# One transformer layer with ternary feed-forward weights: scores grouped, the transition's evictions reordered, the last pair's operands in freed space

## What was changed

Four things are changed.
- The scores of a pair of banks are computed in one place (128 matmuls, slots 18 and 20). The masks move to slots 3 and 18, behind other 128x128 work, and the transpositions `xnT` go two to a slot into slots 18, 20, 21 and 22.
- At the transition from attention to feed-forward, ScalarE takes all eight groups of transposed values out of PSUM before it takes the first feed-forward product; one more eviction changes places.
- For the last pair, weight tiles 6 to 27 of the down product are loaded by GpSimd into the space of gate and up weights that are no longer needed; the residual rows come into new tiles in that space too, and the transpositions no longer have the previous pair's stores and those loads between them.
- For the last pair, the hidden rows of the first block are rounded and transposed before those of the second, and the second block's scaling moves from GpSimd to VectorE. GpSimd's scaling of the first block stands behind all loads of its queue.

```diff
-XNT_SLOT = {17: (0,), 18: (1,), 19: (2,), 20: (3,), 21: (4, 5), 22: (6, 7)}
+XNT_SLOT = {18: (0, 1), 20: (2, 3), 21: (4, 5), 22: (6, 7)}
 STAT_SLOT = {5: 0, 7: 1, 8: 2, 9: 3}
 APPLY_SLOT = {11: 0, 13: 1, 14: 2, 15: 3}
-SCORE_SLOT = {16: (0, 0), 17: (0, 1), 18: (0, 2), 19: (0, 3), 20: (1, 0), 21: (1, 1), 22: (1, 2), 23: (1, 3)}
+MASK_SLOT = {3: 0, 18: 1}
+SCORE_SLOT = {18: 0, 20: 1}
 SUM_SLOTS = (0, 1, 3, 4, 6, 7, 9, 10, 12, 13, 15, 16, 18, 19, 21, 22)
+QLAST = ((0, 0), (0, 1), (0, 2), (0, 3), (1, 0), (1, 1), (1, 2), (1, 3))
 QORDER = ((0, 0), (0, 1), (1, 0), (0, 2), (0, 3), (1, 1), (1, 2), (1, 3))
...
+        wlast = [wgu[(h - 6) // 7][:, ((h - 6) % 7) * 2048:((h - 6) % 7 + 1) * 2048] for h in range(6, 28)]
+        olast = [at(f"olast{i}", [128, D], F32, (36 + 4 * i) * KB) for i in range(2)]
         xk1 = [at(f"xk1_{i}", [128, D], F16, (144, 14)[i] * KB) for i in range(2)]
...
         def gu_weight(c, o):
+        def q_order(j):
+            return QLAST if j == npair - 1 else QORDER
+        def out_tile(j):
+            return olast if j == npair - 1 else outb
...
                     for s in range(NSUB):
-                if j >= 1:
+                if 1 <= j < npair - 1:
                     sync.wait_ge(SM[f"s_out{b}"], 16 * j)
-                sync.dma_start(out=outb[b][:], in_=xnew_h[k * 128:(k + 1) * 128, :]).then_inc(SM[f"s_rl{b}"], 16)
+                if j == npair - 1:
+                    sync.wait_ge(SM["t_gu"], 28 * j + 14)
+                landed = f"s_rll{b}" if j == npair - 1 else f"s_rl{b}"
+                sync.dma_start(out=out_tile(j)[b][:], in_=xnew_h[k * 128:(k + 1) * 128, :]).then_inc(SM[landed], 16)
             def store_out(j, b):
                 k = 2 * j + b
                 sync.wait_ge(SM["v_dr"], 8 * j + (8, 7)[b])
-                sync.dma_start(out=out_h[k * 128:(k + 1) * 128, :], in_=outb[b][:]).then_inc(SM[f"s_out{b}"], 16)
+                sync.dma_start(out=out_h[k * 128:(k + 1) * 128, :], in_=out_tile(j)[b][:]).then_inc(SM[f"s_out{b}"], 16)
...
             for c in (5, 6, 7):
-            for p in range(npair + 1):
+            for p in range(npair):
                 if p >= 1:
...
                         if k + 1 < ntot:
+            load_out(npair - 1, 0)
+            load_out(npair - 1, 1)
+            for i in range(8):
+                hq_transpose(npair - 1, i)
+            store_out(npair - 2, 1)
+            store_out(npair - 2, 0)
             store_out(npair - 1, 1)
...
+            def load_last(h):
+                g.dma_start(out=wlast[h - 6],
+                            in_=wdn_h[DN_OPERAND[h // 4], :, 4 * (h % 4):4 * (h % 4) + 4, :].rearrange("p m f -> p (m f)")
+                            ).then_inc(SM["s_wla" if h < 20 else "s_wlb"], 16)
             def h_scale_round(j, i):
-                b, q = QORDER[i]
+                b, q = q_order(j)[i]
                 L = 48 * b
+                if j == npair - 1 and b == 1:
+                    return
                 g.wait_ge(SM["v_hs"], 2 * j + b + 1)
...
                     for h in range(18, 28):
-                if p < npair:
-                    for h in range(6):
-                        load_ring(p, h)
+                        if p == npair - 1 and h == 19:
+                            g.wait_ge(SM["t_gu"], 28 * p + 7)
+                        if p == npair - 1 and h == 26:
+                            g.wait_ge(SM["t_gu"], 28 * p + 14)
+                        if p == npair - 1 and h >= 19:
+                            load_last(2 * h - 32)
+                            load_last(2 * h - 31)
+                if p == npair - 1:
+                    g.wait_ge(SM["t_gu"], 28 * p + 14)
+                    for h in range(24, 28):
+                        load_last(h)
+                for h in range(6):
+                    load_ring(p, h)
+            for i in range(8):
+                h_scale_round(npair - 1, i)
...
-            def scores(it, pr, qd):
-                if qd == 0:
-                    if pr == 0:
-                        t.wait_ge(SM["a_qkv"], 24 * it + 16)
-                        if it >= 1:
-                            t.wait_ge(SM["v_s1"], 4 * it - 2)
-                    elif it >= 1:
-                        t.wait_ge(SM["a_AV"], 4 * it)
-                        t.wait_ge(SM["o_AV"], 4 * it)
-                    for half in range(2):
-                        t.matmul(PS[pr][half][:], c_id[:], c_mask[:], start=True, stop=False)
-                for j in range(4 * qd, 4 * qd + 4):
+            def mask(it, pr):
+                if it >= 1 and pr == 0:
+                    t.wait_ge(SM["v_s1"], 4 * it - 2)
+                if it >= 1 and pr == 1:
+                    t.wait_ge(SM["a_AV"], 4 * it)
+                    t.wait_ge(SM["o_AV"], 4 * it)
+                for half in range(2):
+                    t.matmul(PS[pr][half][:], c_id[:], c_mask[:], start=True, stop=False)
+            def scores(it, pr):
+                if pr == 0:
+                    t.wait_ge(SM["a_qkv"], 24 * it + 16)
+                for j in range(16):
                     for b in range(4):
...
-                if qd == 3:
-                    ins.then_inc(SM["t_S"], 1)
+                ins.then_inc(SM["t_S"], 1)
...
                 for x in range(first, first + count):
-                    if m % 4 == 0:
+                    last = j == npair - 1 and x >= 24
+                    if m % 4 == 0 and not last:
                         t.wait_ge(SM[f"s_rw{w % 6}"], 16 * (w // 6 + 1))
+                    if x == 24 and last:
+                        t.wait_ge(SM["s_wla"], 16 * 14)
+                    if x == 80 and last:
+                        t.wait_ge(SM["s_wlb"], 16 * 8)
+                    operand = wlast[x // 4 - 6] if last else ring[w % 6][:]
                     if i < 2 and m % 8 == 0:
...
-                                   ring[w % 6][:, (m % 4) * 512:(m % 4 + 1) * 512],
+                                   operand[:, (m % 4) * 512:(m % 4 + 1) * 512],
                                    start=(m == 0 and i in (0, 1, 3, 5)), stop=(m == 15),
...
                     if c in SCORE_SLOT:
-                        scores(it, *SCORE_SLOT[c])
+                        scores(it, SCORE_SLOT[c])
                     if it + 1 < nt and c in XNT_SLOT:
                         for g in XNT_SLOT[c]:
                             xnT(it + 1, g)
+                    if c in MASK_SLOT:
+                        mask(it, MASK_SLOT[c])
             a = nt - 1
...
             def h_round(j, i):
-                b, q = QORDER[i]
-                sc.wait_ge(SM["g_p1"], 8 * j + i + 1)
+                b, q = q_order(j)[i]
+                if j == npair - 1 and b == 1:
+                    sc.wait_ge(SM["v_p1"], q + 1)
+                else:
+                    sc.wait_ge(SM["g_p1"], 8 * j + i + 1)
                 sc.activation(m16[q][b][:], m_sb[q][b][:], AF.Copy, bias=-MAGIC).then_inc(SM["a_q2"], 1)
...
                     if it == nt - 1 and c == 18:
-            for g in range(4):
+            for g in range(8):
                 vT_ev(a, g)
                 if g in (1, 3):
                     expo(a, 1, g // 2)
             take_p1(0)
+            av_ev(a, 0, 0)
             x_round(2)
-            for g in range(4, 8):
-                vT_ev(a, g)
-            av_ev(a, 0, 0)
             av_ev(a, 1, 0)
...
             def add_out(j, r):
-                o = outb[b][:, col * 512:(col + 1) * 512]
-                if r in (0, 2):
+                o = out_tile(j)[b][:, col * 512:(col + 1) * 512]
+                if r in (0, 2) and j < npair - 1:
                     v.wait_ge(SM[f"s_rl{b}"], 16 * (j + 1))
+                if r in (0, 2) and j == npair - 1:
+                    v.wait_ge(SM[f"s_rll{b}"], 16)
                 v.wait_ge(SM["t_dh"], 28 * j + 4 * made)
...
                 if u == 3:
-                    if p >= 1:
+                    if 1 <= p < npair - 1:
                         add_out(j, 7)
             j = npair - 1
+            for q in range(4):
+                TS(m_sb[q][1][:], m_sb[q][1][:], ln2[:, 90:91], MAGIC, ALU.mult, ALU.add).then_inc(SM["v_p1"], 1)
+            add_out(npair - 2, 7)
             add_out(j, 0)
```

More of the change, by code:

```diff
@@ L143, in build_nc @@
             "v_hs", "g_p1", "a_q2", *[f"s_hT{b}{q}" for b in range(2) for q in range(4)],
-            "v_as", "t_dh", "v_dr",
+            "v_as", "t_dh", "v_dr", "v_p1", "s_wla", "s_wlb", "s_rll0", "s_rll1",
         ]
```

## What the kernel has to compute

```python
def attn(x, Wqkv, Wproj, bproj):          # x: (32, 2048, 1024)
    qkv = einsum('bnm,fm->bnf', x, Wqkv).reshape(b, n, 16, -1)
    q, k, v = ...                         # 16 heads of 64 for every token
    scores = einsum('bnhd,bngd->bnhg', q, k) / 8   # among the 16 heads of ONE token
    out = einsum('bnhg,bngd->bnhd', softmax(scores), v)
    return einsum('bni,mi->bnm', out.reshape(b, n, -1), Wproj) + bproj

def bitlinear(x, w):                      # rows of x rounded to 8 bits, w to -1, 0, 1
    return einsum('bsi,oi->bso', act_quant(x), weight_quant(w))

x = x + attn(layernorm(x), Wqkv, Wproj, bproj)
h = layernorm(x)
x = x + bitlinear(silu(bitlinear(h, w_gate)) * bitlinear(h, w_up), w_down)   # 1024 -> 4096 -> 1024
```

## The kernel as it stood

| what | before |
|---|---|
| time, median of 3 runs (range) | 3671.45 us (3654.29 to 3672.1) |
| the profiled execution's own time | 3666.44 us |
| its span, slowest core (all cores) | 3664.6 us (3635.9 to 3664.6) |
| busy: TensorE, VectorE, ScalarE, GpSimd | 95%, 72%, 42%, 32% |
| granted TensorE clock, mean | 0.986 |
| chain that ended last | PE 77%, DVE 6%, DMA 6%, DVEq 5%, issue 4% |
| score matmuls, 64x32 tiles | 4096, 40.6 us busy |
| load of one ring tile (256 KB): issue on GpSimd, to landing | 547 ns, 4.3 us |

### Profiler output for the unedited kernel

One profiled execution on the slowest core, in us unless ns is written; L12 is line 12 of the kernel. 1 busy time (PEld: TensorE's weight loads), 2 busy tenths in 40 slices (PEclk: granted clock), 3 DMA queues, 4 the chain that ended last, 5 costly groups with the idle time before them and its releaser, 6 DMA issues.

```text
span 3664.6 us, 90358 instructions; the slowest of 8 cores (3635.9 to 3664.6 us)
## 1 busy us (share of the span) xinstructions
PE 3487.3 (95%) x34466; PEld 1945.3 (53%) x34498; DVE 2645.0 (72%) x3509; ACT 1527.9 (42%) x1958; POOL 1173.1 (32%) x1634
## 2 busy tenths in 40 slices
PE   6999999999889899999999999999999999999997
PEld 5777777776767544444444444444444444444442
DVE  2444338877688688788878887878788878887873
ACT  2555554333334243344334433443344334434431
POOL 1111112333333223343334333433343334333433
PEclk9999999999999999999999999999999999999997
DMA  9656655566655567788777877887778677877877
GB/s 198 199 187 211 218 180 167 189 193 195 204 181 180 201 176 176 178 185 181 175 175 180 189 170 178 178 193 170 171 185 186 175 181 182 189 170 184 185 169 175
DMA packets 504166, 674.13 MB, mean 184 GB/s; under 512 B 364160, under 2 KB 364416, under 8 KB 501888
## 3 DMA queue, kind: packets, MB, share of 16 engines
q0 software_dynamic: 108720, 366.04, 38.1%
q1 hardware_dynamic: 395024, 302.32, 34.0%
HBM read 501.49 MB, written 89.13 MB: 161 GB/s over the span
## 4 chain that ended last, share of the span: by engine, by line
PE 77%; DVE 6%; DMA 6%; DVEq 5%; issue 4%; ACT 1%; SPq 1%; POOL 0%; ACTq 0%; POOLq 0%
PE pp L692 38%; PE pp L715 18%; PE pp L561 12%; PE pp L640 5%; DMA xk<-xnb 3%; DVE q L1033 1%; DMA x_ln<-x 1%; DVEq L1032 1%; PE pp L543 1%; PE pp L563 1%; DVEq L1159 1%; PE pp L620 1%; DMA wgu_scr<-tq 1%; PE pp L584 1%; DVE T L1109 1%
## 5 line engine op out<-in xcount | busy, mean ns | idle before, releaser
L692 PE MATMUL pp<-wgu,xk 128*128 128x512 fp8e4 x4096 | 948.1, 379 | 0.0
L493 POOL DMA_DIRECT2D ring<-wdn_scr x896 | 489.9, 547 | 1368.2 <-PE pp L715 1232.6
L715 PE MATMUL pp<-ring,dA 128*128 128x512 fp8e4 x3584 | 871.3, 382 | 22.2 <-DMA dA<-mh 14.8
L561 PE MATMUL pp<-xn_fm,wqkv_sb 128*64 128x256 bf16 x6144 | 751.5, 278 | 18.0 <-issue 13.9
L563 PE MATMUL pp<-xn_fm,wqkv_sb 128*64 128x256 bf16 x6144 | 752.3, 278 | 11.4 <-issue 11.4
L692 PE MATMUL pp<-wgu,xS 128*128 128x512 fp8e4 x3072 | 715.0, 379 | 19.4 <-DVE T L1109 19.3
L561 PEld LDWEIGHTS pp<-xn_fm,wqkv_sb 128*64 128x64 bf16 x6144 | 656.8, 112 | 79.6 <-issue 56.4
L563 PEld LDWEIGHTS pp<-xn_fm,wqkv_sb 128*64 128x64 bf16 x6144 | 657.0, 112 | 6.0 <-issue 6.0
L692 PEld LDWEIGHTS pp<-wgu,xk 128*128 128x128 f16 x4096 | 400.6, 98 | 484.2 <-issue 3.8
L715 PEld LDWEIGHTS pp<-ring,dA 128*128 128x128 f16 x3584 | 351.6, 98 | 455.8 <-issue 41.2
L692 PEld LDWEIGHTS pp<-wgu,xS 128*128 128x128 f16 x3072 | 298.1, 98 | 388.8 <-issue 38.2
(11 more groups left out here) (105 smaller groups left out, 3334.6 us busy)
## 6 DMA issues: line engine op xcount, KB each, us to landing
ring<-wdn_scr POOLq DMA_DIRECT2D x896, 256.0 KB, 4.3
x_ln<-x SPq DMA_DIRECT2D x64, 512.0 KB, 6.7
stage<-wuT POOLq DMA_DIRECT2D x64, 512.0 KB, 4.8
stage<-wgT POOLq DMA_DIRECT2D x64, 512.0 KB, 4.8
x_res<-x SPq DMA_DIRECT2D x64, 512.0 KB, 9.7
stage<-wdT POOLq DMA_DIRECT2D x64, 512.0 KB, 4.8
xnew_scr<-x_res SPq DMA_DIRECT2D x64, 512.0 KB, 5.8
xnb<-xnew_scr SPq DMA_DIRECT2D x64, 512.0 KB, 4.4
```

Source lines behind the costliest of these rows:

```text
L493: g.dma_start(out=ring[w % 6][:], in_=wdn_h[DN_OPERAND[h // 4], :, 4 * (h % 4):4 * (h % 4) + 4, :].rearrange("p m f -> p (m f)")).then_inc ...
L561: t.matmul(bank[0:64, hh * 256:(hh + 1) * 256], w, xf[:, m * 512:m * 512 + 256], start=(m == 0), stop=(m == 7))
L692: ins = t.matmul(bank[:, h * 512:(h + 1) * 512], row[:, m * 128:(m + 1) * 128], w[:, m * 512:(m + 1) * 512], start=(m == 0 and i in (0, 1, ...
L715: ins = t.matmul(P[4 + i % 2][:], rows[i][:, m * 128:(m + 1) * 128], ring[w % 6][:, (m % 4) * 512:(m % 4 + 1) * 512], start=(m == 0 and i ...
```

## A guess before measuring

TensorE, 95% busy, was taken to bound the kernel nearly everywhere; 32 us (scores), 2 (transition) and 6 (end) sum to 40 us less. With some possibly lost to ring crowding, the forecast was 3635 us, range 3612 to 3660.

## Measured

Slower: a run takes 1.2% more time than it did.

The changed kernel takes 3709.38 us as the median of four runs (3702.89 to 4187.63), the kernel before 3665.51 us beside it. The ratio is 1.0117 (95% interval 1.0076 to 1.0158): 1.2% slower, where 3635 us was forecast.

The account below looks back on a forecast made before the run.

Parts of the forecast that it names:

- The scores: Attention: four of eight score visits in a group go, two more lose their score part; 2.0 us a group, 32 us.
- the 0.45: Attention, slot 17: of 0.74 us for scores and four transpositions, some 0.45 us goes into changing tile shape, in and out.
- The long run's pace: Attention: 128 scores in a row may run no faster than 8 ns a piece; the gain is then 1.4 us a group.
- Long runs waiting for instructions: Attention: long runs of scores wait for instructions; with the extra loads nothing is left, 3680 us; chance of slower 0.03.
- the way to the other side: Whole kernel: extra loads and long score runs' waits for instructions leave no gain, time 3680 us; chance of slower 0.03.
- extra loads: Last quarter: GpSimd's 22 more loads hold up the pair before's ring and the first block's scaling by 15 us or more.
- The transition: Attention to feed-forward: last two groups of transposed values wait 2.43 us for an eviction; about 2 us go.
- The end: Last pair and after: the second block's sums start earlier and the ring waits go; 6 us.
- The second block's sums: End: they start at 3635.15, when the last transposition has landed; estimated to start 5 us earlier.

## Review

### Why the prediction was wrong

The main cause of the slowdown: 128 score matmuls in one run, each with its own weight load, are 256 instructions that TensorE uses up in about 1 us, and the next block of 256 arrives too late: all 23 pauses inside the scores of the slowest core end at multiples of 256 instructions. Put into the old kernel alone, these runs lengthened it by 1.7% (ratio 1.0174) and its attention by 48.0 us; with the run cut to 64 and everything else of the change kept, the attention fell from 1286.4 to 1226.6 us and the kernel to 0.9972 of the old one (0.9944 to 1.0001). In the changed kernel 101 blocks were used up in under 3 us (six cores), and behind 99 of them TensorE paused; with runs of 64 no block was.

- **The scores, forecast at 32 us less: the step that failed.** The prediction took what leaves TensorE's stream straight off the time, at some 0.45 us for each place of 32 scores that goes, and its sum has no term for waiting on instructions. Three things stand in its place. TensorE's idle time in the attention grew by 32.3 us (93.2 to 125.5, means over cores, without the wait at the start), 27.0 of them pauses ahead of scores (20.7 to 47.7). At the lower clock TensorE was busy for 40.7 us more (43.7 to 84.4), and half of that, 20.4 us, is lost. And the gain was over-sized: the 24 slots of a group, each at the tenth percentile of its length, sum to 70.1 us before and 69.7 us after, some 0.5 us a group, 7.7 us in all. 32.3 and 20.4, less 7.7, make 45.0 us; measured are 44.8. With the long runs alone in the old kernel the same sum, 29.3 and 20.5, less 1.4, makes 48.4 us, and 48.0 were measured.
- **Gathering the scores itself saved nothing.** With the rest of the change kept, the 24 slots sum to 69.7 us with runs of 32, 69.6 with runs of 64 and 69.7 with runs of 128; the 0.5 us belong to the masks and transpositions. Going from the QKV product to 32 scores and back costs 0.34 us, of which 0.12 is the scores, so 0.22 and not 0.45 is the change of shape; the 0.45 was read in a slot that holds transpositions too. What fewer places save, the slower pace of a long run takes back.
- **The long run's pace was seen as a risk, and only as a smaller gain.** The prediction allowed that a long run goes at 8 ns a matmul and gave 1.4 us a group for it; by its own numbers, 256 scores at 8 ns against 0.12 us for each 32 (1.1 us more), it would be 0.9. The pace is as it feared: 95 of them last 0.91 us, less the 0.17 of one record, so 7.7 ns each, where 32 last 0.30 us, so 4 ns. In the trace the first 32 of a run mostly start 3.4 ns apart and those from the 33rd on 8.3 ns, with one step of some 70 ns between. The Trainium skill, page "Advanced Engine Details and Errata", section "Engine Queue Depths", gives TensorE a queue of 64; the trace fits it, since 32 weight loads with their matmuls are 64 instructions.
- **Long runs waiting for instructions was named as the way to the other side**, but without a price of its own, beside extra loads priced at 15 us or more, at 3680 us and with a chance of 3% for slower. The sign was there: on its slowest core the old kernel already had 21.4 us of idle "issue" time ahead of its scores, more than in any other row of its matmuls (13.9 us in the larger of the two rows of the QKV product, the next), and the prediction gave it no term.
- **The transition, forecast at 2 us less, was about right.** The longer wait of its last two groups for the eviction fell from 2.43 to 0.42 us on the slowest cores, and the first pair by 2.4 us (85.5 to 83.2, mean over cores); it is 1.4 to 3.3 us shorter in the four kernels that have this part of the change.
- **The end, forecast at 6 us less, was right in kind and too small.** The second block's sums were to start 5 us earlier; measured from the last gate and up product they start 12.4 us earlier (32.8 to 20.4). The sums' wait for the last transposition fell from 13.49 to 1.53 us on the slowest cores, and with shorter waits the clock's last slice stands at 9 tenths instead of 7, which the forecast left out. The stretch behind the last pair shrank by 17.3 us. The last pair grew by 5.3 us: the added loads held up the ring, whose waits there grew from nothing to 2.6 us (means over cores), and 3.0 us of it ran at the lower clock, none before. That is 12 us net. With the attention put back and the rest kept, the kernel measured 0.9957 of the old one (0.9930 to 0.9985).

### What to carry to other kernels

Before short instructions are gathered into long runs, count them: TensorE's instructions arrive in blocks of 256, and a run that uses up most of a block in 1 us outruns a fetch whose packet begins some 2.4 us before the work goes on. In the changed kernel, blocks used up in under 3 us ended in a pause 98 times in 100, those that lasted 6 us or more 6 times. Idle time that the profile puts down to "issue" in front of tiny matmuls was the sign of it here, and a pause can cost a second time through the clock. Work of longer instructions between short runs, here a QKV chunk between runs of 32 or 64 scores, kept every block above 3 us, and changing the tile shape for such a run and back cost only 0.2 us.

### What was not expected of the hardware

Every one of the 23 pauses inside the score runs of the slowest core resumes at a multiple of 256 instructions from the others, and in the two that were followed packet by packet, of 2.58 and 5.29 us, it does so 2.3 to 2.5 us after an instruction packet of 16 KB begins. Blocks also end inside runs of 32, and the kernel before has 20.7 us of idle time ahead of its scores; with runs of 64 it is hardly more (24.5 us), and the attention is the shortest measured here (1226.6 us; 1232.8 with runs of 32, one profiled execution each). For the whole kernel runs of 32 and of 64 can't be told apart (0.9969 and 0.9972).
